# An attention stage on one core: where VectorE makes the low parts of the early probability units

## The chip, the cores and the metric

The kernel runs on one core of a Trainium2 chip. The metric is the device time of one execution in microseconds; the median of the runs shown stands for a kernel.

## The reference

The network has two layers, each an attention and a feed-forward block, each with a residual sum and a layer norm. The change touches only the attention of the second layer: 1024 tokens of width 256, 32 query heads of width 128, 4 heads of keys and values, RMS norm and rotation of queries and keys, a causal softmax. Cut to that part:

```python
q = _rms_norm((h @ Wq).reshape(b, s, 32, 128), q_norm_w)
k = _rms_norm((h @ Wk).reshape(b, s, 4, 128), k_norm_w)
v = (h @ Wv).reshape(b, s, 4, 128)
q, k = _apply_rope(q, k, cos, sin)
scores = jnp.einsum('bhqd,bhkd->bhqk', q, k) * scaling
scores = jnp.where(causal, scores, finfo.min)
attn = softmax(scores)
out = jnp.einsum('bhqk,bhkd->bhqd', attn, v) @ Wo
```

(The reference has a batch of 2 with 256 tokens in its own set-up; the input used here is one sequence of 1024 tokens.)

## The kernel before, in words

The kernel runs four stages one after the other: retention, feed-forward, attention (attention_stage), and a mixture of experts. Every engine has its own instruction stream, written out by hand, and the streams meet only through semaphores. Each matmul operand in 32 bits is split in a high part (written by ScalarE) and a low part (what is left, by VectorE or POOL), and a product is three matmuls: high by high, high by low, low by high (split_matmul, lines 50 to 52).

The attention stage goes over the 4 key-value heads (g). Each head has 16 slots (s): two sets of 4 query heads, by 8 tiles of 128 tokens. The tiles of a set come in the order 0, 7, 1, 6, 2, 5, 3, 4 (ORDER). A slot scores one tile for its 4 query heads h = 0 to 3, against (tile + 1) x 128 keys, and at the same time it weighs the values of the slot before. So the work of slot s - 1 (transposes of the probabilities in units of 128 keys, their high and low parts, the products with the values) is woven between the scores of slot s. A unit kt of slot s - 1 goes: TensorE transposes it for all 4 heads into one PSUM bank (transpose_probs, line 1208), ScalarE copies out the high part (prob_high, line 939), VectorE subtracts it from the bank and writes the low part (prob_low, line 1058), and TensorE multiplies both with the values (weigh_values). The early units are the first 4 where slot s - 1 had tile 4 or more, else up to 2 (early); the others come as arrivals(s - 1, j) behind the scores of the heads. A unit's bank is free for the next user of it when its low part is done (take_turn).

The scores of one head go: TensorE's matmuls into bank 2 x (h % 2) and, for over 512 keys, the one after it (scores); VectorE's scaling with the mask and the row's minimum of the negated scores (scale_scores, line 1046), which frees nothing but lets ScalarE go on; ScalarE's exponential with the row sum (exp, line 929). The scores of head h + 2 take the same banks and wait for the exponential of head h:

```python
if n >= 2:
    pe.wait_ge(exp_done, g * STEPS * SET + n - 1)      # line 1189
```

ScalarE's order in a slot is: squares of the next queries, exp 0, prob_high of the early units, exp 1, prob_high of arrivals 0, exp 2, prob_high of arrivals 1, (in four slots the squares of the next head's keys), query_high, exp 3, prob_high of arrivals 2 and 3, the copy of the output (lines 947 to 977). VectorE's order is: rope of the next queries (line 1026), scale 0, scale 1, prob_low of the early units, row_totals (the reciprocal of line 1052, which SP stores and spreads by two DMAs), add_output (line 1064), prob_low of arrivals 0, scale 2, prob_low of arrivals 1, (in four slots key_rope, in one key_scale), scale 3, query_low (line 1033), prob_low of arrivals 2 and 3. TensorE's order is: scores 0 and 1, transposes of the early units, output of slot s - 3, weigh_values 0, scores 2, (in slots 10 to 13 keys_values, the next head's keys and values, which waits for y_done of add_output), weigh_values 1, scores 3, transpose_queries (line 1183), weigh_values 2, project of slot s + 2 (which in these slots waits for key_rope's kv_read), weigh_values 3. The last head has no next keys and values.

The lines that the change and the prediction touch are those of VectorE's slot (1081 to 1115), scale_scores, prob_low, row_totals and add_output in it, and the waits of scores, take_turn, project and keys_values on TensorE.

Of the kernel before, what the change touches and what calls it, by code (L numbers as in the profile page):

```python
# [564 lines left out]
def attention_stage(nc, ps, x_tok, xT_h, xT_l, ident, operands, d):  # L565
# [6 lines left out]
    with ExitStack() as ctx:  # L572
# [55 lines left out]
        def tile_of(s):  # L628
            return ORDER[s % NT]
# [13 lines left out]
        def early(s):  # L643

            return list(range(min(4 if tile_of(s) >= NT // 2 else 2, tile_of(s) + 1)))
# [40 lines left out]
        def score_bank(s, h):  # L686

            L = (tile_of(s) + 1) * P
            if L <= HALF:
                return ps[:, 2 * (h % 2), 0:L]  # L690
            return ps[:, 2 * (h % 2):2 * (h % 2) + 2, :].rearrange("p a n -> p (a n)")[:, 0:L]
# [19 lines left out]
        def exists(s, last):  # L711
            return 0 <= s < (STEPS if last else 2 * STEPS)
# [282 lines left out]
        def _(dve):  # L995
# [18 lines left out]
            def values_low(head):  # L1014
                dve.wait_ge(v_hi, head + 1)
                dve.tensor_tensor(v_l[:], vraw[:], v_h[:].bitcast(F32), ALU.subtract).then_inc(v_lo, 1)

            def slot(g, s, last=False):
# [17 lines left out]
                def scale_scores(s, hh):  # L1036

                    scored = dve.to_reg(g * STEPS * SET + SET * s + hh + 1)
                    if hh == 0:
                        rooted = dve.to_reg(g * STEPS + s + 1)  # L1040
                    dve.wait_ge(mask_loaded, 16)
                    dve.wait_ge(score_mm, scored)
                    if hh == 0:
                        dve.wait_ge(q_rs, rooted)
                    L = (tile_of(s) + 1) * P
                    dve.tensor_tensor_reduce(out=score_bank(s, hh), in0=score_bank(s, hh), in1=mask[:, S - L:S],  # L1046
                                             scale=nqrs[:, s % 2, hh:hh + 1], scalar=-MASKED, op0=ALU.add,
                                             op1=ALU.min, accum_out=nbias[:, s % 2, hh:hh + 1]).then_inc(nbias_done, 1)

                def row_totals(s):  # L1050
                    dve.wait_ge(exp_done, g * STEPS * SET + SET * s + SET)
                    dve.reciprocal(rtotal[:, s % 2, :], total[:, s % 2, :]).then_inc(rtotal_done, 1)

                def prob_low(s, tiles):
                    for kt in tiles:
                        u = first_unit[s] + kt
                        dve.wait_ge(pT_hi, g * UNITS + u + 1)
                        dve.tensor_tensor(pT_l[:, u % FBUF, :], turn_bank(("p", s, kt)),  # L1058
                                          pT_h[:, u % FBUF, :].bitcast(F32), ALU.subtract).then_inc(pT_lo, 1)
# [21 lines left out]
                scored, values = exists(s, last), exists(s - 1, last)  # L1081
                if exists(s + 1, last):
                    rope(s + 1)
                if scored:
                    scale_scores(s, 0)
                    scale_scores(s, 1)
                if values:
                    prob_low(s - 1, early(s - 1))
                    row_totals(s - 1)
                if s % STEPS == 1 and scored:  # L1090
                    values_low(g + s // STEPS)
                if exists(s - 3, last):
# [24 lines left out]
            for p in range(NT // 2):  # L1117
                key_rope(0, p, p)
            slot(0, -1)
            dve.wait_ge(mask_loaded, 16)  # L1120
            for s in range(ROT):
                slot(0, s)
            with dve.Fori(0, NKV - 1) as g:
                for s in range(ROT, STEPS + ROT):
                    slot(g, s)
# [577 lines left out]
```

## Time and profile before

| | |
|---|---|
| median of 3 runs | 1321.77 us (1319.72 to 1322.13) |
| profiled execution, its own time | 1324.33 us |
| its span, first to last instruction | 1322.5 us |
| mean granted TensorE clock | 0.952 of full speed |
| attention stage in the span | about 186 to 1000 us |

The span is cut by the profile into groups of instructions by line and tile, with busy time, mean duration and what ended the idle time ahead of them. L1058 is line 1058 of the kernel. PE is TensorE, DVE VectorE, ACT ScalarE, SP the engine that issues the DMAs here. An instruction's duration overlaps the start of the next one on its engine a little, so the spacing of starts is some 0.08 to 0.1 us shorter than the duration.

### The profile page before, as it was taken

The numbers are of one execution on the slowest core, as the hardware profiler recorded it, in microseconds if no ns is written. First come the engines' busy times: TensorE is split into PE (matmuls) and PEld (weight loads), VectorE is DVE, ScalarE is ACT, GpSimd is POOL, SyncE is SP. The second block draws the span as 40 slices with busy tenths as digits, with TensorE's granted clock in tenths as the row PEclk, the third lists the DMA queues.
The fourth block names the chain that finished last, engine by engine and source line by source line (L and its number), as shares of the span: only waits on it lengthen the run. The fifth ranks groups of instructions, "written<-read, shape, count | busy, mean of one in ns | idle before, by whom it ended". The sixth has DMA issues, their size and how long they took to land. (4 is left out here: it accounts for less than half of the span.)

```text
span 1322.5 us, 24641 instructions
## 1 busy us (share of the span) xinstructions
PE 1223.5 (93%) x7168; PEld 1057.2 (80%) x7168; DVE 953.8 (72%) x2018; ACT 698.7 (53%) x1860; POOL 643.3 (49%) x664
## 2 busy tenths in 40 slices
PE   6789879999999999999999999999995999999995
PEld 5757768888878888888878888888885788888885
DVE  3857657677667757667767677677674699999997
ACT  3003246566656656656656566566561455555552
POOL 0600056465646655555746575565443255545552
PEclk9868879999999999999999999999996799999998
DMA  9300011110021120011021120111112111111100
GB/s 282 95 0 1 2 48 25 32 55 21 18 57 20 23 67 18 25 49 25 18 67 25 17 57 17 26 24 23 21 25 62 45 49 48 48 44 41 46 12 32
DMA packets 37039, 53.23 MB, mean 40 GB/s; under 512 B 12368, under 2 KB 21392, under 8 KB 35888
## 3 DMA queue, kind: packets, MB, share of 16 engines
q1 hardware_dynamic: 36912, 51.75, 14.8%
q8 instruction: 54, 0.88, 0.3%
q14 instruction: 73, 0.60, 0.2%
HBM read 50.55 MB, written 1.18 MB: 39 GB/s over the span
## 5 line engine op out<-in xcount | busy, mean ns | idle before, releaser
L929 ACT ACTIVATE a_probs<-ps,a_nbias 128x128 f32<-128x128 f32 (+7 forms) x256 | 192.7, 753 | 152.5 <-DVE a_nbias L1046 151.8
L1046 DVE CUSTOM_DVE_ANT_0 ps<-ps,a_mask,a_nqrs 128x128 f32<-128x128 f32 (+7 forms) x256 | 206.9, 822 | 63.9 <-issue 40.1
L1058 DVE TENSOR_TENSOR a_pT_l<-ps,a_pT_h 128x512 fp32r<-128x512 f32 x288 | 185.1, 684 | 92.5 <-ACT a_pT_h L939 92.5
L816 POOL TENSOR_TENSOR a_oT<-a_oT,a_recip 128x512 f32<-128x512 f32 x64 | 99.3, 1552 | 252.9 <-ACT a_oT L977 229.4
L939 ACT ACTIVATE a_pT_h<-ps 128x512 fp32r<-128x512 f32 x288 | 159.6, 619 | 11.9 <-PE ps L1208 10.9
L1208 PE MATMUL ps<-ident,a_probs 128*128 128x128 f32 x1152 | 156.1, 276 | 4.3 <-DVE a_pT_l L1058 3.7
L1384 POOL TENSOR_TENSOR m_act_l<-m_act_f,m_act_h 128x512 fp32r<-128x512 f32 x64 | 82.8, 1293 | 150.7 <-ACT m_act_h L1442 150.7
L1208 PEld LDWEIGHTS ps<-ident,a_probs 128*128 128x128 f32 x1152 | 131.9, 141 | 16.6 <-DVE a_pT_l L1058 6.9
L50 PE MATMUL ps<-a_kT_h,a_qT_h 128*128 128x512 f32 (+3 forms) x384 | 133.0, 346 | 11.7 <-issue 5.1
L51 PE MATMUL ps<-a_kT_l,a_qT_h 128*128 128x512 f32 (+3 forms) x384 | 134.1, 349 | 0.0
L52 PE MATMUL ps<-a_kT_h,a_qT_l 128*128 128x512 f32 (+3 forms) x384 | 133.5, 348 | 0.0
L50 PE MATMUL ps<-a_pT_h,a_v_h 128*128 128x512 f32 x288 | 125.9, 437 | 0.0
L51 PE MATMUL ps<-a_pT_l,a_v_h 128*128 128x512 f32 x288 | 114.4, 397 | 0.0
L52 PE MATMUL ps<-a_pT_h,a_v_l 128*128 128x512 f32 x288 | 114.2, 397 | 0.0
L1500 DVE SCALAR_TENSOR_TENSOR x_tok<-ps,m_coef,x_tok 128x256 f32<-128x256 f32 x256 | 105.7, 476 | 0.0
L50 PE MATMUL ps<-xT_h,m_w_h 128*128 128x512 f32 x256 | 103.7, 405 | 0.3 <-DVE m_logit L1459 0.3
L51 PE MATMUL ps<-xT_l,m_w_h 128*128 128x512 f32 x256 | 103.0, 402 | 0.0
L52 PE MATMUL ps<-xT_h,m_w_l 128*128 128x512 f32 x256 | 102.6, 401 | 0.0
L50 PEld LDWEIGHTS ps<-a_kT_h,a_qT_h 128*128 128x128 f32 x384 | 72.9, 190 | 31.8 <-issue 12.9
L977 ACT ACTIVATE a_oT<-ps 128x512 f32<-128x512 f32 x64 | 38.4, 599 | 101.5 <-PE ps L52 101.0
L827 POOL TENSOR_TENSOR a_oT_l<-a_oT,a_oT_h 128x512 fp32r<-128x512 f32 x64 | 82.6, 1291 | 9.6 <-POOL a_oT_h L823 6.6
L807 POOL TENSOR_TENSOR a_qsum<-a_qrot 128x512 f32<-128x512 f32 x64 | 83.5, 1305 | 5.1
(206 smaller groups left out, 3232.0 us busy)
## 6 DMA issues: line engine op xcount, KB each, us to landing
a_recip<-recip_rows SPq DMA_DIRECT2D x64, 256.0 KB, 3.6
m_raw<-in_m_w SPq DMA_DIRECT2D x32, 385.0 KB, 3.0
a_wset<-in_a_wset SPq DMA_DIRECT2D x8, 1024.0 KB, 6.2
r_xT<-in_xT SPq DMA_DIRECT2D x1, 1024.0 KB, 5.8
x_tok<-in_x SPq DMA_DIRECT2D x1, 1024.0 KB, 9.4
f_quant<-in_f_up_q SPq DMA_DIRECT2D x1, 1024.0 KB, 11.9
f_scale<-in_f_up_scale SPq DMA_DIRECT2D x2, 512.0 KB, 11.7
f_quant<-in_f_down_q SPq DMA_DIRECT2D x1, 1024.0 KB, 13.9
```

Of the source, the lines that this page charges most:

```text
L50: pe.matmul(out, w_h, x_h, start=start, stop=False)
L51: pe.matmul(out, w_h, x_l, start=False, stop=False)
L52: return pe.matmul(out, w_l, x_h, start=False, stop=stop)
L807: pool.tensor_tensor(qsum[:], qrot[:, 0, :], qrot[:, 1, :], ALU.add).then_inc(q_sum, 1)
L816: pool.tensor_tensor(oT[:].rearrange("p (h q) -> p h q", h=SET), oT[:].rearrange("p (h q) -> p h q", h=SET), recip[:].rearrange("p (q h) - ...
L929: act.activation(probs[:, s % 2, h, 0:L], score_bank(s, h), ACT.Exp, scale=-1.0, bias=nbias[:, s % 2, h:h + 1], accum_out=total[:, s % 2, ...
L939: act.activation(pT_h[:, u % FBUF, :], turn_bank(("p", s, kt)), ACT.Copy).then_inc(pT_hi, 1)
L1046: dve.tensor_tensor_reduce(out=score_bank(s, hh), in0=score_bank(s, hh), in1=mask[:, S - L:S], scale=nqrs[:, s % 2, hh:hh + 1], scalar=-MA ...
L1058: dve.tensor_tensor(pT_l[:, u % FBUF, :], turn_bank(("p", s, kt)), pT_h[:, u % FBUF, :].bitcast(F32), ALU.subtract).then_inc(pT_lo, 1)
L1208: end = pe.transpose(turn_bank(("p", s, kt))[:, h * P:(h + 1) * P], probs[:, s % 2, h, kt * P:(kt + 1) * P], ident)
L1384: pool.tensor_tensor(act_l[:, m % 4, :], act_f[:, m % 2, :], act_h[:, m % 4, :].bitcast(F32), ALU.subtract).then_inc(act_lo, 1)
L1500: last = dve.scalar_tensor_tensor(out=x_tok[:, t, :], in0=ps[:, 4 + 2 * th + q // 2, (q % 2) * D:(q % 2 + 1) * D], scalar=c, in1=x_tok[:, ...
```

## The change

VectorE's order in a slot changes: prob_low of the early units of slot s - 1 and row_totals of slot s - 1 now stand between scale_scores of head 0 and scale_scores of head 1. The other engines' orders, all waits, buffers and DMAs stay as they are.

```diff
                 if scored:
                     scale_scores(s, 0)
-                    scale_scores(s, 1)
                 if values:
                     prob_low(s - 1, early(s - 1))
                     row_totals(s - 1)
+                if scored:
+                    scale_scores(s, 1)
                 if s % STEPS == 1 and scored:
                     values_low(g + s // STEPS)
                 if exists(s - 3, last):
```

## Rows read from the trace of the kernel before

**Rows 1.** The page, busy time by engine.
```profile
PE 1223.5 (93%) x7168; PEld 1057.2 (80%) x7168; DVE 953.8 (72%) x2018; ACT 698.7 (53%) x1860; POOL 643.3 (49%) x664
```

**Rows 2.** Windows: stretch, its length, busy time by engine, granted clock, DMA share, GB/s.
```profile
186.00:1000.00 814.00, 782.28 (x4710) 679.49 (x4710) 565.75 (x1228) 500.76 (x1496) 467.43 (x522) 0.99 0.13 31
```

**Rows 3.** Waits of TensorE, 186 to 1001 us: total, times, longest.
```profile
PE ps L1183 <- DVE a_pT_l L1058: 6.7, 12, 1.3
...
PE ps L1208 <- DVE a_pT_l L1058: 3.7, 9, 1.3
```

**Rows 4.** Waits of VectorE, whole span: total, times, longest.
```profile
DVE a_pT_l L1058 <- ACT a_pT_h L939: 92.5, 109, 2.3
```

**Rows 5.** Timeline of VectorE, slot of tile 7: start, duration, line, idle before.
```profile
605.30 1.29 DVE L1046 CUSTOM_DVE_ANT_0 ps<-ps,a_mask,a_nqrs 128x1024 f32<-128x1024 f32 x1
...
607.03 0.69 DVE L1058 TENSOR_TENSOR a_pT_l<-ps,a_pT_h 128x512 fp32r<-128x512 f32 x1 [0.37 <-ACT a_pT_h L939]
...
607.72 1.19 DVE L1016 TENSOR_TENSOR a_v_l<-a_vraw,a_v_h 128x1024 fp32r<-128x1024 f32 x1
```

**Rows 6.** Timeline of ScalarE, the same slot: the exponential of head 1.
```profile
606.88 1.12 ACT L929 ACTIVATE a_probs<-ps,a_nbias 128x1024 f32<-128x1024 f32 x1
```

**Rows 7.** Timeline of TensorE: scores of head 3, and of the next slot.
```profile
608.23 0.41 PE L50 MATMUL ps<-a_kT_h,a_qT_h 128*128 128x512 f32 x1
...
613.10 0.35 PE L50 MATMUL ps<-a_kT_h,a_qT_h 128*128 128x256 f32 x1 [0.78 <-DVE a_qT_l L1033]
```

**Rows 8.** Timeline of all engines, first slot of tile 7.
```profile
194.63 1.11 ACT L929 ACTIVATE a_probs<-ps,a_nbias 128x1024 f32<-128x1024 f32 x1 [1.22 <-DVE a_nbias L1046]
...
195.89 0.50 PE L50 MATMUL ps<-a_kT_h,a_qT_h 128*128 128x512 f32 x1 [0.95 <-ACT a_probs L929]
```

**Rows 9.** Timelines of VectorE, ScalarE and TensorE, slot of tile 6.
```profile
630.28 1.16 DVE L1046 CUSTOM_DVE_ANT_0 ps<-ps,a_mask,a_nqrs 128x896 f32<-128x896 f32 x1
...
633.11 0.17 DVE L1052 RECIPROCAL a_rtotal<-a_total 128x4 f32<-128x4 f32 x1
...
635.04 1.01 ACT L929 ACTIVATE a_probs<-ps,a_nbias 128x896 f32<-128x896 f32 x1 [1.69 <-DVE a_nbias L1046]
...
634.19 0.40 PE L50 MATMUL ps<-a_kT_h,a_qT_h 128*128 128x512 f32 x1
```

**Rows 10.** Timelines of VectorE, ScalarE and TensorE, slot of tile 2.
```profile
643.43 0.17 DVE L1052 RECIPROCAL a_rtotal<-a_total 128x4 f32<-128x4 f32 x1
...
644.42 0.61 DVE L1046 CUSTOM_DVE_ANT_0 ps<-ps,a_mask,a_nqrs 128x384 f32<-128x384 f32 x1
...
646.32 1.29 DVE L1058 TENSOR_TENSOR a_pT_l<-ps,a_pT_h 128x512 fp32r<-128x512 f32 x2 [1.23 <-ACT a_pT_h L939]
...
645.13 0.58 ACT L929 ACTIVATE a_probs<-ps,a_nbias 128x384 f32<-128x384 f32 x1 [1.62 <-DVE a_nbias L1046]
...
645.70 1.07 ACT L939 ACTIVATE a_pT_h<-ps 128x512 fp32r<-128x512 f32 x2
...
647.74 0.65 PE L1183 MATMUL ps<-ident,a_qsum 128*128 128x128 f32 x4 [0.94 <-DVE a_pT_l L1058]
```

**Rows 11.** Timelines of VectorE and TensorE, slot of tile 5 with keys and values.
```profile
554.39 0.17 DVE L1052 RECIPROCAL a_rtotal<-a_total 128x4 f32<-128x4 f32 x1
...
555.25 0.69 DVE L1058 TENSOR_TENSOR a_pT_l<-ps,a_pT_h 128x512 fp32r<-128x512 f32 x1 [0.39 <-ACT a_pT_h L939]
...
559.32 0.28 DVE L697 TENSOR_TENSOR a_krot<-ps,a_sinw 128x128 f32<-128x128 f32 x1
...
559.79 0.39 PE L50 MATMUL ps<-a_wset_h,xT_h 128*128 128x512 f32 x1
```

**Rows 12.** Timeline of TensorE behind two idle stretches; a window, columns of rows 2.
```profile
379.63 0.65 PE L1183 MATMUL ps<-ident,a_qsum 128*128 128x128 f32 x4 [2.46 <-DVE a_kT_l L1071]
...
795.21 0.65 PE L1183 MATMUL ps<-ident,a_qsum 128*128 128x128 f32 x4 [2.46 <-DVE a_kT_l L1071]
...
380.20:383.70 3.50, 3.50 (x10) 2.77 (x10) 0.69 (x1) 0.60 (x1) 0.00 (x0) 0.52 0.00 0
```

## The prediction

> **What bounds the kernel now.** I read the page's busy times first [rows 1]: TensorE is busy for 93% of the span, VectorE for 72%, ScalarE for 53%. The windows then show the attention stage, 186 to 1000 us: TensorE is busy in 782.28 of 814 us, at a granted clock of 0.99 [rows 2]. So this stage lasts as long as TensorE's matmuls and the gaps between them. The waits of TensorE in that stretch name the gaps that the moved code could touch: 6.7 and 3.7 us for low parts of probability units [rows 3]. VectorE's own waits show the other side: ahead of 109 groups of low parts it stands idle, 92.5 us in all, because ScalarE has not yet written the high part [rows 4]. Then I read timelines, slot by slot, for one whole half of a head (592 to 679 us) and one with the next head's keys and values in it (485 to 592 us), and in each the question was what the early low parts wait for and who needs head 1's scaling next.
>
> **What the change does.** Nothing is added or removed; no DMA moves. In every slot with values, VectorE does the early low parts (1 to 4 instructions) and the reciprocal before the scaling of head 1, not after. The reciprocal's store on SP's queue follows the reciprocal, which keeps its time; POOL's queue is not passed. The gain that this could bring needs early low parts that wait behind head 1's scaling. They don't: in the slot that scores tile 7, the scaling starts at 605.30 and the low part at 607.03, after an idle 0.37 us that ended with ScalarE's high part [rows 5]. Every early group of the two halves that I read has such an idle stretch ahead of it, 0.35 to 1.5 us. So the gain is 0.
>
> **What it costs.** Head 1's scaling now waits for ScalarE's high parts, and ScalarE's exponential of head 1 waits for the scaling; TensorE's scores of head 3 wait for that exponential, as they reuse its bank (line 1189). ScalarE's queue holds, behind that exponential, the high parts of the later units, the exponential of head 2 and the high part of the next queries. VectorE's holds add_output, later low parts, the scaling of heads 2 and 3.
>
> *Slot of tile 7, the worst.* The scaling of head 1 starts where the instruction behind the reciprocal started, at 607.72 [rows 5]. It takes 1.29 us [rows 5], and ScalarE starts some 0.08 us after its end, at 609.09. TensorE may start 1.26 us after an exponential of 1024 columns starts: 194.63 to 195.89, a case where it did wait [rows 8]. That is 610.35. Head 3's scores started at 608.23 [rows 7], so TensorE stands idle for 2.12 us where before it had none. In a head's first half the next slot already waited 0.78 us for the low part of the queries [rows 7], and this wait is swallowed: net 1.34. In the second half the same walk gives 1.97.
>
> *Slot of tile 6.* The scaling starts at 633.20 (0.09 behind the reciprocal's start) instead of 630.28, takes 1.16 [rows 9] plus 0.09, the exponential 1.01 plus 0.15: scores of head 3 can start at 635.61, and started at 634.19 [rows 9]. Cost 1.42.
>
> *Slot of tile 2.* Here head 3's scores come late enough, but the alternation of the two engines gets longer. Scaling of head 1 at 643.51, its exponential at 644.22, the high part of unit 4 at 644.79, its low part at 645.41, the scaling of head 2 at 646.01 where it was 644.42, the exponential of head 2 at 646.72 where it was 645.13 (scaling to exponential 0.71, exponential to high part 0.57, high part to low part 0.62, each the spacing of the same pair in [rows 10]; a low part takes 0.60 from start to start). The low parts of units 5 and 6 follow 1.59 us later than at 646.32, and TensorE's transposes of the queries wait for unit 6, whose bank they take; they already waited 0.94 [rows 10]. Cost 1.59, an idle stretch of 2.53. Tile 1 goes the same way: 1.35.
>
> *Slots with keys and values* (10 to 13 of a head, three heads). The extra matmuls give cover to head 3's scores, but VectorE's rotation of the keys, which the next projection waits for, is pushed back. In the slot of tile 5 the reciprocal starts at 554.39; scaling 554.47, exponential 1.11 later, high part of unit 2 another 0.89 later, its low part 0.62 behind that: 557.09 instead of 555.25, 1.84 later. The last piece of the rotation moves from 559.32 to 561.16 and ends at 561.44; the projection started at 559.79 [rows 11]. Cost 1.7. In the slot of tile 6, add_output, which now comes behind the scaling, also holds up the keys' matmuls: 1.1.
>
> *The sum.* First halves, tiles 0, 7, 1, 6, 2, 5, 3, 4 in order: 0.2 + 1.34 + 1.35 + 1.42 + 1.59 + 0.8 + 0 + 0 = 6.7, four times: 26.8. Second halves with keys and values: 0.4 + 1.97 + 0.33 + 1.1 + 0.6 + 1.7 + 0.9 + 0.2 = 7.2, three times: 21.6. The last head's second half: 7.3. Together 56 us of new waits. The slots of tiles 3 and 4 cost little since their tails hold 0.5 to 1.5 us of slack.
>
> *The clock.* Longer gaps may also cost TensorE its clock. In this stage six idle stretches of 2.2 to 2.8 us stand in the trace; after five of them the granted clock fell to its lower level, 1.2 GHz; for one, idle 2.46 us before 379.63, the window just behind shows 0.52 of full speed in 3.5 us [rows 12], so 1.7 us of full-rate work lost. After the 2.46 us before 795.21 [rows 12] it did not fall. The change makes 8 gaps of about 2.1 us (tile 7) and 5 of about 2.5 (tile 2). Bounds: none falls, 0; all do, 13 x 1.7 = 22 us. I take 7 of the 13, 12 us: the 2.5 us gaps lie among those after which it fell, the 2.1 us ones just under them. The Trainium skill (TensorE: Matmul & The Clock Gate, section "HAM oscillation") has it that gaps as short as these leave the clock alone. By that rule the term would be 0 and the time 1378; the five cases here speak against it.
>
> So 1324.3 (the profiled execution: its span of 1322.5 and 1.8 around it) + 56 + 12 = 1392.3, and against the median, which is 2.6 lower, **1390 us**.
>
> **The rivals.**
> 1. *Waits only in part* (0.2): my walk lets every delay last to the slot's end. If half is swallowed by slack that the two halves don't show, as happens with the 0.78 us above, and the clock holds, 28 us: 1350; with some of the clock, 1365.
> 2. *The alternation becomes the bound* (0.16): VectorE and ScalarE carry their lateness into the next slot, all 13 gaps cost the clock and further ones of 1.4 to 1.7 us do too (13 more, 22 us): 56 + 22 + 22 gives 1422. Against it: VectorE waits for TensorE ahead of most rotations of the queries.
> 3. *No change* (0.05): TensorE is the busy engine, and a reordering on one at 72% hides under it. The Trainium skill (Perfetto Trace Analysis, section "Identifying the Most-Contended Engine") says to look for the bottleneck in the engine of highest occupancy, and by that rule the time stays 1322. It would need head 3's scores to start over 2 us after the exponential they wait for; in the slot of tile 7 the exponential starts at 606.88, so they could start at 608.14, and they start at 608.23 [rows 6, 7]. The cover is 0.1 us.
> 4. *Faster* (0.04): early low parts free TensorE's banks sooner, and its waits for them go. Price at most 6.7 + 3.7 = 10.4 us [rows 3]: 1311. It decides only where the high part is ready before VectorE has finished head 1's scaling, which the 92.5 us of idle time [rows 4] speaks against; it would take that idle time not to be real.
>
> **How the numbers follow.** The forecast (waits of about 56 us, the clock somewhere between its bounds) has 0.55 and spans 1376 to 1402. About 0.2% (2.6 us) is what a measurement of this kernel can tell from no change. The range takes in the upper part of rival 1 and the lower part of rival 2: 1360 to 1412, with 0.8. Faster 0.04, within 0.2% 0.05, slower 0.91.
>
> **What would show it.** In the changed kernel's waits of TensorE a new line for the scores (L50) on ScalarE's a_probs, some 13 times and about 1.4 to 2.1 us each, near 25 us in all; the waits of the queries' transposes (L1183) on a_pT_l grown from 6.7 to near 20 us; a new wait of the projections on the rotated keys. VectorE's idle ahead of L1058 should stay, and idle ahead of its scaling (L1046) should not shrink. TensorE's busy time should grow only with a lower clock: its granted clock in 186 to 1070 us should go from 0.99 to about 0.97. I am wrong if no such wait on a_probs shows up, if they are under 1 us in the slots of tile 7, or if the clock stays at 0.99 in spite of gaps over 2 us; then the last term falls and the time is near 1378.

## The result and the profile after

The changed kernel takes 1399.56 us (median of 4 runs, 1398.5 to 1401.1), beside 1321.95 for the kernel before in the same comparison: ratio 1.058, 95% interval 1.0547 to 1.0614. It is slower by 78 us. The forecast was 1390, with a range of 1360 to 1412.

The attention stage holds all of it. The page's busy times, and the window over the stage (columns of rows 2):

```profile
PE 1250.2 (89%) x7168; PEld 1070.2 (76%) x7168; DVE 949.8 (68%) x2018; ACT 701.9 (50%) x1860; POOL 641.7 (46%) x664
```

```profile
186.00:1076.00 890.00, 806.41 (x4697) 689.99 (x4698) 560.87 (x1233) 504.39 (x1500) 463.51 (x521) 0.97 0.11 28
```

Against [rows 2] the window is 76 us longer, TensorE is busy 24.1 us more (806.41 - 782.28) and idle 51.9 us more (83.6 against 31.7). So two thirds of the loss are waits, and the rest is the same matmuls at a lower clock: 0.97 granted, not 0.99. The page's groups of VectorE's low parts and ScalarE's exponentials (busy, mean ns, then idle before and who ended it) show who waits for whom:

```profile
L929 ACT ACTIVATE a_probs<-ps,a_nbias 128x128 f32<-128x128 f32 (+7 forms) x256 | 190.5, 744 | 241.4 <-DVE a_nbias L1046 240.8
L1058 DVE TENSOR_TENSOR a_pT_l<-ps,a_pT_h 128x512 fp32r<-128x512 f32 x288 | 184.8, 685 | 182.1 <-ACT a_pT_h L939 182.1
```

VectorE's idle time ahead of the low parts did not get shorter by the move. It doubled, from the 92.5 us of [rows 4] to 182.1, because VectorE now stands there with head 1's scaling undone. TensorE's waits in the stage (total, times, longest; lines behind the moved ones are one higher now):

```profile
PE ps L50 <- ACT a_probs L929: 27.8, 26, 2.3
PE ps L1184 <- DVE a_pT_l L1058: 21.2, 13, 2.5
PE ps L50 <- issue: 9.0, 2, 4.7
PE ps L1184 <- DVE a_kT_l L1071: 7.6, 3, 2.5
PE ps L50 <- DVE x_tok L1064: 5.5, 9, 1.1
PE ps L50 <- DVE a_qT_l L1033: 3.8, 4, 1.2
PE ps L1209 <- DVE a_pT_l L1058: 3.5, 9, 1.1
PE ps L50 <- DVE a_krot L697: 3.1, 3, 1.1
```

In the kernel before, three of these stood as follows (the second line of the view above stands against 6.7 us in [rows 3]):

```profile
PE ps L50 <- issue: 5.1, 2, 2.8
PE ps L50 <- DVE a_qT_l L1033: 3.4, 8, 0.8
PE ps L50 <- ACT a_probs L929: 3.2, 2, 2.3
```

So the scores' wait on the exponential went from 3.2 to 27.8 us. The line with "issue" (nothing that the profile shows ended the wait) belongs to the turns of the loops: each engine runs slots 7 to 15 of a head and 0 to 6 of the next as the body of a loop with three passes, and between the passes, twice, its stream turns back. That these two gaps grow was not in the forecast. The lines of x_tok (add_output) and a_krot (the keys' rotation) are new. The 3.5 us against the 3.7 of [rows 3] are all that the move won.

One slot of tile 7, VectorE, ScalarE and TensorE, in the timelines (start, duration, line, idle before), to lay beside [rows 5 to 7]:

```profile
646.42 0.69 DVE L1058 TENSOR_TENSOR a_pT_l<-ps,a_pT_h 128x512 fp32r<-128x512 f32 x1 [1.76 <-ACT a_pT_h L939]
647.02 0.17 DVE L1052 RECIPROCAL a_rtotal<-a_total 128x4 f32<-128x4 f32 x1
647.11 1.26 DVE L1046 CUSTOM_DVE_ANT_0 ps<-ps,a_mask,a_nqrs 128x1024 f32<-128x1024 f32 x1
```

```profile
648.46 1.11 ACT L929 ACTIVATE a_probs<-ps,a_nbias 128x1024 f32<-128x1024 f32 x1 [2.08 <-DVE a_nbias L1046]
```

```profile
649.72 0.50 PE L50 MATMUL ps<-a_kT_h,a_qT_h 128*128 128x512 f32 x1 [1.95 <-ACT a_probs L929]
```

From the scaling to the scores are 2.61 us; the walk of the prediction had 2.63 (607.72 to 610.35). The gap is 1.95 us where 2.12 were worked out. The other gaps, in a slot of tile 2, in a slot of tile 5 with keys, and at the two turns of the loops, all from TensorE's timeline:

```profile
692.79 1.11 PE L1184 MATMUL ps<-ident,a_qsum 128*128 128x128 f32 x4 [2.55 <-DVE a_pT_l L1058]
...
597.35 0.50 PE L50 MATMUL ps<-a_wset_h,xT_h 128*128 128x512 f32 x1 [1.05 <-DVE a_krot L697]
...
501.97 0.79 PE L50 MATMUL ps<-a_kT_h,a_qT_h 128*128 128x512 f32 x1 [4.34 <-issue]
...
728.65 0.79 PE L50 MATMUL ps<-a_kT_h,a_qT_h 128*128 128x512 f32 x1 [4.68 <-issue]
```

The second of these turns in the kernel before:

```profile
679.49 0.49 PE L50 MATMUL ps<-a_kT_h,a_qT_h 128*128 128x512 f32 x1 [2.84 <-issue]
```

And the clock behind three such gaps, by windows (columns of rows 2): behind the gap of 1.95 us before 421.94 in a slot of tile 7, behind the 2.54 us before 466.4 in one of tile 2, and behind an equal gap of 1.95 us before 535.73 in another slot of tile 7, where it stayed up:

```profile
422.90:426.30 3.40, 3.40 (x11) 2.77 (x11) 2.46 (x5) 2.53 (x4) 0.00 (x0) 0.51 0.34 74
467.30:470.70 3.40, 3.40 (x9) 2.62 (x8) 0.69 (x1) 0.91 (x3) 0.00 (x0) 0.50 0.00 0
535.50:539.00 3.50, 3.27 (x16) 2.75 (x17) 1.94 (x5) 2.07 (x6) 0.04 (x1) 1.00 0.31 77
```

Read window by window through the stage, the granted clock is at its lower level 15 times for 58 us in all, two of these stretches twice as long as the others; before it was there 5 times for 17 us. The 41 us more at half the clock are 20.5 us of work, most of the 24.1. The other 3.6 are not accounted for.

### The profile page after: what moved, and what is told of

It is laid out like the page before. It is cut to its first block and busy times, and to the rows that moved or that the text cites. A ratio compares the mean times of both kernels' runs of the same rounds, so it can differ in the third digit from the quotient of the medians.

```text
span 1399.3 us, 24641 instructions
## 1 busy us (share of the span) xinstructions
PE 1250.2 (89%) x7168; PEld 1070.2 (76%) x7168; DVE 949.8 (68%) x2018; ACT 701.9 (50%) x1860; POOL 641.7 (46%) x664
## 3 DMA queue, kind: packets, MB, share of 16 engines
q1 hardware_dynamic: 36912, 51.75, 13.6%
## 5 line engine op out<-in xcount | busy, mean ns | idle before, releaser
L1058 DVE TENSOR_TENSOR a_pT_l<-ps,a_pT_h 128x512 fp32r<-128x512 f32 x288 | 184.8, 685 | 182.1 <-ACT a_pT_h L939 182.1
L1046 DVE CUSTOM_DVE_ANT_0 ps<-ps,a_mask,a_nqrs 128x128 f32<-128x128 f32 (+7 forms) x256 | 206.6, 813 | 60.5 <-issue 40.2
L50 PE MATMUL ps<-a_kT_h,a_qT_h 128*128 128x512 f32 (+3 forms) x384 | 137.9, 359 | 40.6 <-ACT a_probs L929 27.8
L939 ACT ACTIVATE a_pT_h<-ps 128x512 fp32r<-128x512 f32 x288 | 155.6, 612 | 3.3 <-PE ps L1209 3.3
L827 POOL TENSOR_TENSOR a_oT_l<-a_oT,a_oT_h 128x512 fp32r<-128x512 f32 x64 | 85.4, 1334 | 9.6 <-POOL a_oT_h L823 7.4
## 6 DMA issues: line engine op xcount, KB each, us to landing
f_scale<-in_f_up_scale SPq DMA_DIRECT2D x2, 512.0 KB, 11.5
```

What stands on the lines that cost most here:

```text
L50: pe.matmul(out, w_h, x_h, start=start, stop=False)
L827: pool.tensor_tensor(oT_l[:, s % 2, :], oT[:], oT_h[:, s % 2, :].bitcast(F32), ALU.subtract)\
L939: act.activation(pT_h[:, u % FBUF, :], turn_bank(("p", s, kt)), ACT.Copy).then_inc(pT_hi, 1)
```

## The experiments

Each is set against the kernel before, run beside it on the same chip; its median was 1321.0 for the first four below (only_t7 to one_unit), 1322.7 for only_kv, only_t34, lows_only and later_sum, and 1323.7 for only_s6, not_s6 and after_filler.

**only_t7.** The new order only where tile 7 is scored:

```diff
+                moved = tile_of(s) == 7
                 if scored:
                     scale_scores(s, 0)
-                    scale_scores(s, 1)
+                    if not moved:
+                        scale_scores(s, 1)
                 if values:
                     prob_low(s - 1, early(s - 1))
                     row_totals(s - 1)
+                if scored and moved:
+                    scale_scores(s, 1)
```

> The change in the slots that score tile 7 alone (8 of them, one early unit each). My theory: head 1's scaling, now behind the high and low part of the early unit, makes TensorE's scores of head 3 wait about 2.1 us in each (net 1.34 in a head's first half, 1.97 in its second): 13 us of waits, and the clock falls after about half of the 8 gaps, 1.7 us each, 7 us: 1342, range 1335 to 1350. Rival, the delays only matter when slots pile up (the alternation of the two engines carries over from slot to slot): under 5 us, 1322 to 1327. The granted clock should show new stretches at the lower level right behind these gaps.

Measured: 1341.06 us, ratio 1.0145 (1.0118 to 1.0171). TensorE's waits on head 1's exponential grow from 3.2 to 19.1 us:

```profile
PE ps L50 <- ACT a_probs L929: 19.1, 10, 2.4
```

Those are 8 gaps of 1.95 to 2.12 us beside the two of before. The wait for the low part of the queries (3.4 us before) is gone, as the prediction had it swallowed. Six of the eight gaps are followed by a stretch at the lower clock, as here behind the gap before 618.33:

```profile
618.70:622.10 3.40, 3.40 (x12) 2.71 (x11) 2.02 (x3) 1.48 (x3) 0.55 (x1) 0.50 0.30 77
```

So 8 of the 180 low parts that the change moves (288 in all) cost a quarter of the loss. The delays need no pile-up of slots: that rival fell.

**t7_filler.** As only_t7, and TensorE has something to do in the gap (eight products without use, which nothing waits for):

```diff
+                if scored and tile_of(s) == 7:
+                    for _ in range(8):
+                        pe.matmul(ps[:, 6, :], qT_h[:, s % 2, 0:P], kT_h[:, 0:HALF], start=True, stop=True)
                 if scored:
                     scores(s, 3)
```

> As only_t7, and in the same 8 slots TensorE multiplies 8 more times (128x128 by 128x512, some 0.23 us each, 1.9 us in all) into bank 6, which no one reads then, between the scores of head 2 and of head 3, where it would stand idle; the result is unused. If the lower clock is a cost of its own behind these gaps, it goes: the waits' 13 us stay and the clock's part does not, 1335 (range 1332 to 1338), with no stretch at the lower level behind these slots. Rival, the lower clock is hidden by waits that would be there anyway: the same time as only_t7 or some us more.

Measured: 1334.89 us, ratio 1.0094 (1.0065 to 1.0123); 6 us less than only_t7 on the same chip, with more work in it. The slowest of its five executions (1336.1) is faster than the fastest of only_t7's four (1339.5). The timeline shows the eight products in the place of the gap and the scores at the same distance, and the window around them the full clock:

```profile
612.34 1.98 PE L1282 MATMUL ps<-a_kT_h,a_qT_h 128*128 128x512 f32 x8
...
614.46 0.50 PE L50 MATMUL ps<-a_kT_h,a_qT_h 128*128 128x512 f32 x1
```

```profile
612.00:620.00 8.00, 7.86 (x42) 6.22 (x41) 7.57 (x15) 5.01 (x11) 3.62 (x4) 1.00 0.16 33
```

This parts the two costs of a gap: the wait itself (about 14 us over 8 slots) and the clock behind it (about 6). None of the eight places is followed by the lower clock now, so the rival, a clock cost hidden by other waits, fell.

**only_t2.** The new order only where tile 2 is scored: as only_t7, with

```diff
-                moved = tile_of(s) == 7
+                moved = tile_of(s) == 2
```

> The change in the slots that score tile 2 alone (8 slots, four early units each). My theory: the queries' transposes wait 1.59 us longer in the 5 slots without keys and values and 0.6 in the 3 with them, 9.8 us, and all 5 gaps of 2.5 us are followed by the lower clock, 8.5 us: 1340, range 1333 to 1346. Rival, only the score banks (head 3's scores on the exponential of head 1) matter: in this slot those scores have over 1 us of slack, so 1322.

Measured: 1336.21 us, ratio 1.01 (1.0066 to 1.0134), 4 us under the forecast and within its range. The five gaps ahead of the queries' transposes measure 2.46 to 2.56 us (2.53 worked out), but in this execution the clock fell after three of them only. Scores that never wait in these slots don't protect them: the rival fell.

**one_unit.** In all slots, one early unit ahead and the rest behind:

```diff
                 if scored:
                     scale_scores(s, 0)
-                    scale_scores(s, 1)
                 if values:
-                    prob_low(s - 1, early(s - 1))
+                    prob_low(s - 1, early(s - 1)[:1])
+                if scored:
+                    scale_scores(s, 1)
+                if values:
+                    prob_low(s - 1, early(s - 1)[1:])
                     row_totals(s - 1)
```

> In every slot only the first early unit's low part goes ahead of head 1's scaling; the other early units and the reciprocal stay behind it. My theory: in the slots of tile 7 nothing differs from the whole change (there is one early unit): 13 us and about 7 for the clock; in the slots of tile 6, 0.7 us each; in those of tiles 1, 2, 3 ScalarE still writes high parts when head 1's scaling is done, so the exponential of head 1 is not late, but the other low parts are some 0.55 us later: about 0.4 us each in tiles 1 and 2. Sum 27 us: 1349, range 1340 to 1358. Rival, the cost is proportional to the number of units moved: a third of the whole change's 78 us with most of it in the slots of four early units, 1348, but then the waits of the scores in the slots of tile 7 would be under 1 us.

Measured: 1367.34 us, ratio 1.0355 (1.0319 to 1.039). That is outside the range, and both numbers written down were too low by nearly 20 us; the waits of the scores in the slots of tile 7 are there at full size (1.88 us), so the rival's reason fell too. The waits show what I had left out:

```profile
PE ps L50 <- ACT a_probs L929: 21.3, 15, 2.3
PE ps L1186 <- DVE a_pT_l L1058: 11.3, 13, 2.1
PE ps L1211 <- DVE a_pT_l L1058: 8.7, 16, 1.1
PE ps L50 <- issue: 8.2, 2, 5.2
...
PE ps L50 <- DVE x_tok L1064: 5.5, 9, 1.1
```

The transposes of late units (L1211) wait more (8.7 against 3.7) because the low parts behind the scaling free their banks later, add_output holds the keys' matmuls (5.5 against nothing), and one turn of the loops has 5.2 us (the two 8.2 against 5.1). These three make 13.6 of the nearly 20 us; the rest is not taken apart.

**only_kv.** The new order only in the slots with the next head's keys and values: as only_t7, with

```diff
-                moved = tile_of(s) == 7
+                moved = s in KV_PAIRS and not last
```

> The change in slots 10 to 13 of the first three heads alone, the ones with the next head's keys and values. My theory, from the walk of the prediction: 0.33 (tile 1), 1.1 (tile 6), 0.6 (tile 2) and 1.7 us (tile 5), three times, 11.2 us, no gap over 2 us and so no lower clock behind them: 1332, range 1329 to 1336; the waits of TensorE's matmuls on the rotated keys (L697) and on add_output (L1064) appear. Rival, the extra matmuls of these slots cover the delay of head 1's exponential and nothing else waits: 1321 to 1323.

Measured: 1333.36 us, ratio 1.0076 (1.0055 to 1.0096), that is 10 us. Both waits that were named are in the profile: 5.5 us on add_output and 3.1 on the rotated keys, as in the whole change. They add up to 8.6 where 11.2 were forecast. The gaps in the slots of tile 5 are 1.05 us, not 1.7, and the clock fell once more than before, after a gap that this edit doesn't touch. The rival, that nothing else waits, fell.

**only_t34.** The new order only where tiles 3 and 4 are scored: as only_t7, with

```diff
-                moved = tile_of(s) == 7
+                moved = tile_of(s) in (3, 4)
```

> The change in the slots that score tiles 3 and 4 alone (16 slots). My theory: 0 in 10 of them, 0.9 and 0.2 in the three pairs of a second half with keys (key_scale stands there behind the late units): 3.3 us, 1324, range 1321 to 1328. In the profile of the whole change two gaps where the loops of the engines turn (slot 7) grew from 2.2 and 2.8 to 4.3 and 4.7 us; if the late end of the slot of tile 3 causes that, 4 us more come here: 1328. Rival, each moved unit costs something wherever it stands: a quarter of the 78 us, 1341.

Measured: 1336.02 us, ratio 1.0095 (1.0064 to 1.0125): 13 us where 3.3 or 8 were expected, outside the range. A quarter of the 78 us, the rival, would have been 1341; the profile doesn't bear out its reason, that each moved unit costs something wherever it stands. The profiled execution's span is 11.5 us over that of before, and splits in 3.7 us more of waits for the low part of the queries (1.1 in each of three slots of tile 3 with key_scale), 3.8 us more at the turns of the loops, and about 3.4 us of clock: behind each turn the lower level now lasts twice as long:

```profile
684.50:691.30 6.80, 5.40 (x19) 4.83 (x20) 2.30 (x5) 2.34 (x11) 2.00 (x3) 0.50 0.02 7
```

**only_s6 and not_s6.** The loops of the engines turn behind slot 6, a slot of tile 3. only_s6 moves the 4 slots that stand there, not_s6 all the others:

```diff
-                moved = tile_of(s) == 7
+                moved = s % STEPS == 6
```

```diff
-                moved = tile_of(s) == 7
+                moved = s % STEPS != 6
```

> The change in slot 6 of each head alone (tile 3, 4 slots). In two heads the engines' loops turn right behind this slot. The traces so far: where tile 3's last low part ends 3.46 us before TensorE's last product of the slot, TensorE restarts 1.3 to 3.1 us after it (before, only_t7, t7_filler, only_t2, only_kv, later_sum); where it ends 1.55 to 1.73 us before, the gap is 3.9 to 5.8 us (the whole change, lows_only, only_t34). My theory: TensorE's own instruction stream can't run ahead over its last wait, so the turn starts later: 2 turns x 2 us, the longer stretch at the lower clock 2 x 1.7 us, and 0.8 in the last head: 1329, range 1325 to 1332, and the gap at both turns over 3.8 us. Rival, the turns vary by chance and the loss of only_t34 lies in slot 14: 1322, gaps of 2 to 3 us.

Measured: 1327.83 us, ratio 1.003 (1.0015 to 1.0046), 4 us, within the range, half of the 8.2 us that the three terms add up to, and clear of no change. In the profile the two turns have 4 us more of waits and the doubled stretches at the lower clock, but two of the falls of before are absent, so that the stage is at the lower level for 17 us, as before. The clock's share of this loss is therefore not shown. The rival, turns of 2 to 3 us that vary by chance, fell. The two gaps:

```profile
470.78 0.79 PE L50 MATMUL ps<-a_kT_h,a_qT_h 128*128 128x512 f32 x1 [4.65 <-issue]
...
681.13 0.79 PE L50 MATMUL ps<-a_kT_h,a_qT_h 128*128 128x512 f32 x1 [4.41 <-issue]
```

> The whole change but for slot 6 of each head, which keeps the order of before. My theory: the turns of the loops go back to gaps of 2 to 3 us with one short stretch at the lower clock, 7 to 8 us less than the whole change: 1392, range 1388 to 1396. Rival: the turns stay long, since all engines reach them later relative to each other, 1398 to 1401.

Measured: 1391.03 us, ratio 1.05 (1.0472 to 1.0527). The gaps at the turns are back to 1.75 and 2.73 us with everything else moved, so slot 6 is what lengthens them, and the rival, that the turns stay long, fell. In every run with slot 6 as before they are 1.3 to 3.1 us, and in every run with the whole change to it 3.9 to 5.8. one_unit, which moves one of the slot's four early units, has one of either kind (2.95 and 5.24 us). The two ratios, 1.003 and 1.05, add up to nearly that of the whole change (1.058, 1.0547 to 1.0614).

**lows_only.** The reciprocal goes back behind head 1's scaling:

```diff
                 if values:
                     prob_low(s - 1, early(s - 1))
-                    row_totals(s - 1)
                 if scored:
                     scale_scores(s, 1)
+                if values:
+                    row_totals(s - 1)
```

> The early low parts ahead of head 1's scaling as in the whole change, the reciprocal (row_totals) behind it. My theory: the reciprocal is a 0.09 us step on the chain and its two DMAs have microseconds of slack ahead of POOL's division, so nearly all of the cost is that of the low parts: 1399, range 1392 to 1402. Rival, the earlier reciprocal or its DMAs have a share in the loss: below 1390. (The reverse, the reciprocal alone ahead of head 1's scaling, would need a wait of its own and isn't tried.)

Measured: 1393.98 us, ratio 1.0534 (1.05 to 1.0567); the intervals of this ratio and of the whole change's meet. The low parts carry the loss; of the reciprocal's place the times tell nothing. In the profile the gaps of tile 7 are 1.89 us instead of 1.95 and those of tile 2 mostly 2.48 instead of 2.54, which is the reciprocal's step on the chain.

**after_filler.** The whole change, with the eight idle-time products of t7_filler.

> The whole change, and in the 8 slots of tile 7 the 8 unused products of TensorE (0.23 us each) in the gap before the scores of head 3. In the profile of the whole change 4 of these 8 gaps were followed by the lower clock. My theory: those 4 stretches go, 4 x 1.7 us = 7 us less: 1393, range 1388 to 1396. Rival: with a wait of 1.2 to 2.5 us in nearly every slot, what is won in one is lost in the next: within 2 us of the whole change.

Measured: 1390.17 us, ratio 1.0512 (1.0487 to 1.0537), 9 us under the whole change. TensorE's waits on head 1's exponential are down from 27.8 to 10.0 us. 15.8 us of this are the eight gaps, in which it now computes something that nobody reads, and the rest is the stage's first wait, which starts outside the window here. The kernel is faster:

```profile
PE ps L50 <- ACT a_probs L929: 10.0, 18, 1.2
```

So the clock's part stands in the whole change too, and the rival, that nothing is won over the whole change, fell. In this execution the clock also stayed up after one gap of tile 2 and two before the transposes of a new head's queries, which the fillers don't touch; of the 9 us, the four stretches that were filled explain about 7.

**later_sum.** A version meant to beat both kernels: the kernel before, with add_output and values_low behind the scaling of head 2, except in slots 10 to 13.

```diff
-                if s % STEPS == 1 and scored:
-                    values_low(g + s // STEPS)
-                if exists(s - 3, last):
-                    add_output(s - 3)
...
+                first = not scored or (s in KV_PAIRS and not last)
+                if first:
+                    residual()
                 if values:
                     prob_low(s - 1, arrivals(s - 1, 0))
                 if scored:
                     scale_scores(s, 2)
+                if not first:
+                    residual()
```

(residual holds the removed lines and the statistics of the last tiles.)

> The kernel before, with VectorE's add_output and values_low behind the scaling of head 2 instead of ahead of arrivals 0 (not in slots 10 to 13, whose keys wait for add_output). The walk's reverse: the steps that VectorE does between the early low parts and the scaling of head 2 get shorter, 0.3 us for add_output in the 5 slots of tile 2 whose queries' transposes wait 0.94, and up to 0.35 us of the 0.78 us wait in the 3 or 4 first slots of tile 7: 3 us at most, 1318, range 1317 to 1321. Rival: those waits are set by ScalarE's high parts and not by VectorE's steps, 1321 as before.

Measured: 1321.06 us beside 1322.72, ratio 0.9986 (0.997 to 1.0003). The waits that were aimed at shrank (for the queries' low part from 3.4 to 0.4 us, of the queries' transposes from 6.7 to 4.0), but a new one of 4.3 us on add_output takes most of it, and the interval holds no change: open, and too small to matter. That the waits shrank speaks against the rival's reason, that VectorE's steps don't set them.

## Why the prediction was right, and where it was off

- *No gain.* Right, for the reason given: the early low parts did not wait behind head 1's scaling. But the prediction wrote that VectorE's idle time ahead of them should stay, and it doubled (92.5 to 182.1 us); its idle time ahead of the scalings, which should not shrink, went from 63.9 to 60.5. Of the 10.4 us of [rows 3] that could be won at most, 0.2 were.
- *Waits, 56 us.* Mostly right. Idle time of TensorE grew by 51.9 us; 3.9 of these are the turns of the loops, which weren't in the sum, so the walk's own part is 48. Most of the terms that were worked out step by step held: tile 7's gaps were 1.95 instead of 2.12 us, tile 6's 1.2 instead of 1.42, tile 2's 2.55 for 2.53. The ones off were tile 5's, 1.05 instead of 1.7 with keys and about 0.3 instead of the 0.8 that the sum gives without working, and tile 0's 0.2 and 0.4, for which the profile has no wait over 0.25 us.
- *Tiles 3 and 4.* The step that failed. First halves at 0, because "their tails hold" slack: only_t34 measures 13 us where the terms for these tiles add up to 3.3. The waits in the slots with keys were there as forecast (3.7 us); what the sum put at nothing were the turns of the loops, 3.8 us more of waits and twice the time at the lower clock behind them, about 3.4 us. The slack of the slot's tail kept the turns short. The last head's slot of tile 3 waits another 0.8 us there, 1.0 in the whole change.
- *The clock, 12 us.* Right in kind, too small: 20.5 us. After tile 2's gaps it fell 5 times of 5, after tile 7's 4 times of 8, 9 stretches (15 us) where 7 were taken. The other 5 us lie outside the term, at gaps that were there before: two doubled stretches at the turns, and one more fall at the queries' transposes of a new head. Which of the gaps are followed by a fall differs from run to run, so the count of 7 was a guess that came near.
- *The total.* That 1390 came within 10 us of 1399.6 is in part luck: the walk was 8 us too high, the clock 8 too low, and the turns' 4 us were missing.
- *The rule on short gaps.* The Trainium skill (TensorE: Matmul & The Clock Gate, section "HAM oscillation") would have put the clock's term at 0. The trace disagrees here: the clock fell after gaps of 1.95 us, and filling them gave back 6 us of only_t7's 20.
- *The rule on the busiest engine* (the Trainium skill, Perfetto Trace Analysis, section "Identifying the Most-Contended Engine") alone would have had no change. VectorE's share of the span even fell, from 72% to 68%, while its order cost 78 us. The same page's advice to look for the gaps of the busy engine and the semaphore behind each (section "Optimization Strategy") is what the sum was made by.
- *Rival 2* (lateness carried over, all 13 gaps cost the clock, 1422) overstated both: the clock fell after 9 of its 13 gaps and after none of the 20 between 1.0 and 1.6 us, for 20.5 us in all and not 44, and idle time grew by 52 us. That lateness isn't carried over, as slots shift as a whole, fits this and wasn't tried by itself. *Rival 1* (half of it, 1350 to 1365) had too much slack: 48 of the walk's 56 us came.

## What to carry to other kernels

An instruction is only worth moving ahead if it waits for its engine; if it waits for its data, everything behind it inherits that wait, and the price is read from who needs those next. Walk one period of the slowest engine slot by slot, with the spacing of pairs as the trace has them, and look at slots with little cover first: here 8 of 180 moved low parts made a quarter of the loss. On TensorE add the clock to a new gap near 2 us (here it fell after about half of them, for 1.7 us of work each), and check the last slot before a loop turns even where its tail seems to have slack.

## What the runs showed of the hardware

- Gaps of TensorE and its clock, over the profiles of the whole change, not_s6 and only_t7: after gaps of 1.94 to 2.12 us in the slots of tile 7, 13 times of 24 (4, 3 and 6 of 8) a stretch of 3.4 us at the lower level (0.50) followed; after the 20 gaps between 1.0 and 1.6 us in the whole change, never; after the ones of 2.4 to 2.6 us 8 times of 8 in the whole change but 5 of 8 in after_filler and 3 of 5 for those of tile 2 in only_t2, and none followed the 3.05 us before 685.09 in t7_filler. The same gap in the same place of the loop could go either way (in the whole change the 1.95 us before 421.94, with a fall, and before 649.72, without).
- Useless products in idle time made a kernel faster twice: 1341.1 to 1334.9 us, and 1399.6 to 1390.2 us.
- The turn of a loop cost TensorE 1.3 to 3.1 us when VectorE's last low part of the slot ended 3.4 to 3.5 us ahead of the end of TensorE's last product, and 3.9 to 5.8 us when it ended 1.6 to 1.7 us ahead.
